# The copies of P transposed moved ahead in VectorE's order, from step 22 of each group

### What is the reference?

```python
# x: 16 x 128 x 1024, float32; 32 heads of 32, 8 key/value heads
q = (layernorm(x) @ Wq), k = (ctx @ Wk), v = (ctx @ Wv)      # split into heads
scores = einsum('bqhgd,bkhd->bhgqk', q, k) * scale
out = einsum('bhgqk,bkhd->bqhgd', softmax(scores), v)
x = x + tanh(g_xattn) * (out.reshape(b, s, EMBED) @ Wo)
y = layernorm(x)
x = x + tanh(g_ffn) * ((silu(y @ W_gate.T) * (y @ W_up.T)) @ W_down.T)
```

### What was edited?

In VectorE's loop over the steps of a group, the copy of P transposed of unit n - 3 stood last in each step. From step 22 on (UNITS is 32) it now stands right behind the reciprocal, ahead of what of Q, the splits of weight columns and rows, and the attention output falls in the same step. Steps 3 to 21 are as before. No instruction is added or left out.

```diff
@@ -1303,6 +1303,8 @@
                     if 1 <= n < UNITS + 1:
                         invert(g, n - 1)
 
+                    if UNITS - 10 <= n < UNITS + 3:
+                        pt_out(g, n - 3)
                     if n % 4 == 3 and n < UNITS - 8:
                         q_out(g, n // 4 + 2)
                     for i in COL_STEP:
@@ -1313,7 +1315,7 @@
                             split_wr(g, i)
                     if n >= 9 and n % 4 == 1:
                         o_out(g, (n - 9) // 4)
-                    if 3 <= n < UNITS + 3:
+                    if 3 <= n < UNITS - 10:
                         pt_out(g, n - 3)
```

### Where does the old version spend its time?

How to read it: one execution, slowest core, us unless ns; L and a number is a source line. 1 busy time by engine, 2 the same in 40 slices (tenths; PEclk the granted TensorE clock), 3 DMA queues, 4 the chain that set the end, 5 groups by cost and what they waited for, 6 DMA issues and landing times.

```text
span 1920.7 us, 27301 instructions
## 1 busy us (share of the span) xinstructions
PE 1891.1 (98%) x9312; PEld 1556.2 (81%) x9312; DVE 1246.5 (65%) x1718; ACT 821.2 (43%) x1949; POOL 848.2 (44%) x632
## 2 busy tenths in 40 slices
PE   7999999999999999999999999999999999999999
PEld 6878878877887888888888788888888888887887
DVE  6878787797787865555554667765555555545565
ACT  4763682674484533333332344443333333333333
POOL 1330340241144598888888311116666766630000
PEclk9999999999999999999999999999999999999999
DMA  5235317325325244454446866752332232267665
GB/s 206 89 123 178 99 48 252 101 69 209 117 62 204 104 159 152 164 177 161 165 152 217 276 224 214 243 189 78 112 106 100 91 118 101 88 208 242 219 222 183
DMA packets 125947, 298.76 MB, mean 156 GB/s; under 512 B 12704, under 2 KB 21920, under 8 KB 120480
## 3 DMA queue, kind: packets, MB, share of 16 engines
q1 hardware_dynamic: 125568, 297.06, 45.4%
q10 hardware_dynamic: 288, 0.52, 0.1%
HBM read 221.25 MB, written 71.57 MB: 152 GB/s over the span
## 4 chain that ended last, share of the span: by engine, by line
PE 79%; DVE 6%; ACT 6%; issue 3%; DMA 3%; POOL 2%; SPq 0%; POOLq 0%; DVEq 0%; ACTq 0%
PE ps L1592 25%; PE ps L1594 25%; PE ps L1593 25%; ACT pb L910 3%; DVE nmx L1212 1%; DVE pt L1224 1%; DMA xo<-x1d 1%; DMA raw<-ws 1%; PE ps L1642 1%; DVE qo_l L1193 1%; DVE qo_h L1193 1%; ACT wr_h L861 1%; PE ps L1653 1%; PE ps L1690 1%; DVE wc_l L1161 1%
## 5 line engine op out<-in xcount | busy, mean ns | idle before, releaser
L1592 PE MATMUL ps<-xop_h,w_h 128*128 128x512 f32 x1208 | 471.8, 391 | 0.0
L1594 PE MATMUL ps<-xop_h,w_l 128*128 128x512 f32 x1208 | 470.1, 389 | 0.0
L1593 PE MATMUL ps<-xop_l,w_h 128*128 128x512 f32 x1208 | 470.0, 389 | 0.0
L1161 DVE TENSOR_TENSOR bl<-raw,bh 128x1024 fp32r<-128x1024 f32 x154 | 198.3, 1295 | 146.5 <-ACT bh L861 146.4
L1594 PEld LDWEIGHTS ps<-xop_h,w_l 128*128 128x128 f32 x1208 | 226.8, 188 | 46.9
L1592 PEld LDWEIGHTS ps<-xop_h,w_h 128*128 128x128 f32 x1208 | 226.8, 188 | 46.7 <-DVE cc L1404 0.3
L1593 PEld LDWEIGHTS ps<-xop_l,w_h 128*128 128x128 f32 x1208 | 226.9, 188 | 46.3
L861 ACT ACTIVATE bh<-raw 128x1024 fp32r<-128x1024 f32 x154 | 163.1, 1061 | 234.2 <-PE ps L1594 212.9
L1161 DVE TENSOR_TENSOR w_l<-fraw,w_h 128x512 fp32r<-128x512 f32 x130 | 135.7, 1044 | 185.8 <-ACT w_h L861 185.8
L1592 PE MATMUL ps<-bh 128*128 128x512 f32 x616 | 244.9, 398 | 6.3 <-DVE xo L1495 3.5
L1594 PE MATMUL ps<-bh,bl 128*128 128x512 f32 x616 | 241.7, 392 | 0.0
(11 more groups left out here) (156 smaller groups left out, 3412.7 us busy)
## 6 DMA issues: line engine op xcount, KB each, us to landing
fraw<-in_wf SPq DMA_DIRECT2D x42, 1024.0 KB, 5.1
raw<-hs SPq DMA_DIRECT2D x154, 256.0 KB, 3.0
hs<-hsum SPq DMA_DIRECT2D x22, 1280.0 KB, 5.7
raw<-ws SPq DMA_DIRECT2D x110, 256.0 KB, 3.7
wc_raw<-in_wc SPq DMA_DIRECT2D x44, 512.0 KB, 4.5
dw<-in_wd SPq DMA_DIRECT2D x11, 1024.0 KB, 7.8
hs<-hb SPq DMA_DIRECT2D x44, 256.0 KB, 2.0
raw<-in_wd SPq DMA_DIRECT2D x44, 256.0 KB, 3.8
```

Of the source, the lines that this page charges most:

```text
L1161: return nc.vector.tensor_tensor(out, whole, hi.bitcast(F32), ALU.subtract)
L1592: pe.matmul(out, w_hi_, m_h, start=first, stop=False, skip_group_check=goes_on)
L1593: pe.matmul(out, w_hi_, m_l, start=False, stop=False, skip_group_check=goes_on)
L1594: return pe.matmul(out, w_lo_, m_h, start=False, stop=last, skip_group_check=goes_on)
```

### How fast was the old version?

| | before |
| --- | --- |
| median of 3 runs | 1922.78 us (1920.7 to 1924.53) |
| profiled execution | 1922.48 us, span 1920.7 us |
| TensorE busy | 1891.1 us, 98% |
| VectorE busy | 1246.5 us, 65% |
| ScalarE busy | 821.2 us, 43% |
| GpSimd busy | 848.2 us, 44% |
| matmuls, share of the chain that ended last | 79% |
| copies of P transposed, share of that chain | 1% |

### Did it help?

The change makes the kernel faster by a little over 0.2%.

The account below looks back on a forecast made before the run. It took TensorE, 98% busy, to bound the kernel. Waits shorter by 0.25 and 0.4 us made about 0.7 us a group, 2.8 us over four groups: 1922.78 - 2.8 = 1920.0 us, range 1916.5 to 1922.5.

Parts of the forecast that it names:

- within 0.2%: The case that the kernel's time changes by no more than 0.2% either way, given a chance of 0.67.
- TensorE's wait of 0.87 us for the copy at step 22: TensorE's transposes wait 0.87 us for VectorE's copy; with the copy in front they start at about 422.8.
- scores 25: TensorE's next scores, needing Q tile 7: TensorE meets the tile earlier and waits longer, so that first microsecond is not gained.
- Q tile 7: On VectorE, two copies ahead of it as before; it ended at 425.85 and would end at about 425.9.
- the row maximum of unit 24: VectorE's row maximum at 426.50, said to move up by the copy's 0.6 us.
- the wait of the next transposes for GpSimd: TensorE's transposes at 428.56, said to lose 0.25 us of waiting.
- the later wait of 0.91 us for GpSimd: Wait at 439.28 on the chain from row maximum to GpSimd, said to stay and shift with its inputs.
- the sum of 0.7 us a group: The gain claimed for each group in the attention part, about 0.7 us, over four groups 2.8 us.
- the transposes of unit 24: TensorE's transposes at 430.67, said to lose 0.4 us as the copy of 429.85 now stands ahead of the attention output.
- The predicted gain: 2.8 us over four groups, said to last to the end of the kernel.

### Why was the prediction wrong?

It forecast 1920.0 us, within 1916.5 to 1922.5, and "within 0.2%" as the likeliest case; the kernel took 1916.2 us, 4.6 us or 0.24% less than before by the ratio.

**The main cause.** VectorE runs in program order. In step 22 the split of a weight row, which waits 0.37 us for ScalarE, stood ahead of the copy of P transposed, and in step 25 the attention output, which waits 0.31 us for ScalarE, did. With the copy in front, VectorE works during those waits, and the row maxima behind come earlier, 0.6 us by step 22 and 0.4 us more by step 25. In step 22 the wait is not all of it: the split then starts 0.12 us later within the group but takes 1.71 us instead of 1.82, so it ends at the same moment (423.14 before, 421.20 after, which is 1.95 us ahead throughout), and the copy's 0.6 us are hidden whole; the last section takes up why. With the copy of step 22 alone moved, a group became 0.60 us shorter; with that of step 25 alone, 0.40 us; with both, 1.02 us, 4.08 us over four groups, which is the whole change (4.04 us). With those of steps 29, 33 and 34 moved instead, the groups became no shorter (under 0.05 us) and the time stayed (ratio 1.0003).

**Right:** that TensorE's wait of 0.87 us for the copy at step 22 would not be given back whole. It is gone, and scores 25 wait 0.77 us for Q tile 7 instead.

**Right, by a wrong count:** that Q tile 7 ends where it did. It ended at 425.85 before and at 423.88 after, 0.02 us earlier within the group. The prediction said that two copies stood ahead of it as before; before the change only the copy of step 22 did, that of step 23 came behind the tile. The copy of step 22, now hidden, gives 0.6 us, and that of step 23 takes them back.

**Right:** that the row maximum of unit 24 moves up by 0.6 us (0.63 us), that the wait of the next transposes for GpSimd goes (they take another 0.23 us, where 0.25 us was said), and that the later wait of 0.91 us for GpSimd stays and moves with its inputs (0.88 us).

**Wrong: the sum of 0.7 us a group.** The prediction said that the row maxima come 0.6 us earlier and that the last wait of the group hangs on the chain from row maximum to GpSimd. But it did not add along that chain. It added TensorE's waits behind scores 25, 0.25 and 0.4 us, with the gain up to scores 25 put at nothing. Along the chain the gain of step 25, 0.4 us, comes on top of the 0.6 us, and TensorE meets that chain at the transposes of unit 25. The rows there, first the kernel before, then the one after:

```profile
431.04 0.17 DVE L1217 RECIPROCAL rinv<-sums 128x4 f32<-128x4 f32 x1
431.29 1.04 POOL L709 TENSOR_TENSOR pb<-pb,rinv 128x512 f32<-128x512 f32 x1 [1.24 <-DVE rinv L1217]
432.39 0.66 PE L1642 MATMUL ps<-ident,pb 128*128 128x128 f32 x4
```

```profile
428.07 0.18 DVE L1217 RECIPROCAL rinv<-sums 128x4 f32<-128x4 f32 x1
428.33 1.04 POOL L709 TENSOR_TENSOR pb<-pb,rinv 128x512 f32<-128x512 f32 x1 [0.84 <-DVE rinv L1217]
429.43 0.66 PE L1644 MATMUL ps<-ident,pb 128*128 128x128 f32 x4
```

In both kernels the reciprocal releases GpSimd's product, and the transposes start 0.06 us behind the end of that product. Less the 1.95 us, all three are 1.01 or 1.02 us earlier: that, and not 0.7 us, is the gain of a group, 4.0 us instead of 2.8.

On TensorE's side the missing part shows at two places. One is scores 25, put at nothing, because the prediction took the end of Q tile 7 as what held them in both kernels. Before the change it did not. The rows of all engines of the kernel before at that place:

```profile
425.14 1.07 PE L1653 MATMUL ps<-pt,vc 128*32 128x256 f32 x16
...
425.16 0.69 DVE L1193 SCALAR_TENSOR_TENSOR qo_l<-ps,qo_l 64x512 fp32r<-64x512 f32 x1
...
426.14 0.19 PEld L1633 LDWEIGHTS ps<-kb_h,qo_h 128*128 128x128 f32 x1 [0.41 <-DVE qo_l L1193]
426.15 0.39 PE L1633 MATMUL ps<-kb_h,qo_h 128*128 128x256 f32 x1
```

The tile was ready at 425.85, and the scores started at 426.15, right behind the product with V, which itself stood behind the late transposes (1.01 us after the product's start; at the next such place, 433.67 to 434.67, it is 1.00 us). The releaser in brackets names the tile, but its end lies 0.3 us earlier. So these scores came 0.26 us earlier. The other place is the transposes of unit 24, put at 0.4 us and measured at 0.51 us. With the 0.23 us between them TensorE gained 0.26 + 0.23 + 0.51 = 1.00 us. The start of scores 25 does not set the gain of a group, though: with only the copies of steps 22 and 25 moved these scores came 0.84 us earlier, and the group was 1.02 us shorter all the same.

**Off in the base.** 1922.78 us was the median of three runs; over ten it was 1920.53 us, 2.25 us less. That is more than the 1.2 us that the sum lacks. The predicted gain taken off the median of ten gives 1917.7 us, inside the range, and the measured 1916.2 us lies under the range's lower end by 0.3 us.

**What stays open.** The attention part became 4.0 us shorter; the time fell by 4.6 us in the first comparison and by 5.6 us (a ratio of 0.9971) when the full change was run again. Each interval holds 4.0 us (0.9979), but the kernels with the copy of step 22, that of step 25, or both moved also lie 1.3 to 1.7 us lower than their shifts of 2.34, 1.55 and 4.08 us (1922.59 us times 0.0019, 0.0017 and 0.0029 is 3.7, 3.3 and 5.6 us). A part of it goes with TensorE's clock, as the last section shows, but not all: among runs with the same mean clock of 0.999 the kernel before took 1921.0 us on average (10 runs) and the full change 1915.6 us (11 runs), still 5.3 us apart; at 0.998 they are 4.4 us apart, and at 0.997 4.3 us. In the profiles a part lies ahead of anything that the change touches: the first row maximum of the kernel stands at 53.83 us before, at 53.85 and 53.00 us in the two profiles of the full change, and at 52.56 to 52.88 us with the copy of step 22, that of step 25, or both moved. That is one profile each, so whether it belongs to the kernels or to the single execution stays open.

### What carries over to other kernels?

In an in-order queue, find the instruction that waits for another engine and put one that is ready in front of it: what it gains is the time in which VectorE stood still or was held up, not the wait that TensorE had. To size it, add up the gains along the chain that the last wait of the busiest engine hangs on (here VectorE, then GpSimd, then TensorE), and not the waits that the busiest engine loses on the way; here a wait of 0.87 us that went away was met again one instruction later as one of 0.77 us. Before a releaser's end is taken as the limit, its end is compared with the start of the instruction: a gap of some tenths means that something else held it.

### What did the runs show of the hardware?

**VectorE's split beside GpSimd's product.** The split of a weight row, 128 x 1024, took 1.82 us before and 1.71 us after at step 22. A split of the same shape, of a weight column, took 1.21 us at 444.49 in the same group of the kernel before, with no product of GpSimd beside it. In both cases GpSimd's product with two SBUF inputs was running when it began (421.03 to 422.07 before, 419.08 to 420.12 after). The Trainium skill, "SBUF — State Buffer", section "Who interferes with whom", says that a VectorE instruction with two SBUF inputs contends with a GpSimd instruction that reads SBUF, and calls the port pair that the two share an exclusive lock. If the split, which came second, got nothing done until the product ended, it would end at GpSimd's end plus 1.21 us, at 423.28 and 421.33; the trace has 423.14 and 421.20, so it agrees within 0.15 us. This is why the split of step 22 could start 0.12 us later within the group and end no later: in both kernels it ended 1.07 or 1.08 us behind GpSimd's product.

**TensorE's clock behind a wait in the feed-forward part.** Near 1095 us, in the feed-forward part, TensorE waits 3.5 us for VectorE, which itself waits for the load of a tile that it adds the product to (`xo`), in every kernel here. During this wait or within 1 us behind it the granted clock falls from 1.00 to 0.50 (2.4 to 1.2 GHz) for a while. Windows of TensorE in the kernel before, then after; the columns are us, TensorE busy (its products), granted clock, DMA share and GB/s:

```profile
1094.00:1096.00 2.00, 0.80 (x4) 1.00 1.04 385
1096.00:1098.00 2.00, 0.00 (x0) 0.79 1.06 390
1098.00:1100.00 2.00, 1.72 (x4) 0.50 0.74 271
1100.00:1102.00 2.00, 2.00 (x6) 0.50 0.13 40
1102.00:1104.00 2.00, 2.00 (x6) 0.50 0.91 325
1104.00:1106.00 2.00, 2.00 (x10) 1.00 0.72 201
```

```profile
1092.00:1094.00 2.00, 0.06 (x1) 1.00 1.05 386
1094.00:1096.00 2.00, 2.00 (x5) 0.52 0.56 204
1096.00:1098.00 2.00, 2.00 (x8) 0.63 0.30 31
1098.00:1100.00 2.00, 2.00 (x10) 1.00 0.82 305
```

Before, TensorE starts again at 1098.28 us and works at half clock until 1104 us, 5.7 us. After, the two windows at 0.52 and 0.63 hold 1.9 and 1.5 us of it (2 us times 0.48 and 0.37, over 0.5), 3.4 us in all. At half clock half the work is done, so the 2.3 us less are worth 1.2 us by estimate. At a later wait, near 1740 us, the clock fell in the profile before, where TensorE waited 2.0 us, and did not in the one after, where it waited 2.9 us, so the length of the wait alone does not decide. The outcome differs from run to run of one kernel: 10 of the 41 runs of the kernel before that stand beside the experiments had a mean clock of 0.999, and so had 29 of the 47 runs of the kernels whose groups got shorter. The 18 runs of the full change took 1915.6 us on average at 0.999 and 1918.8 us at 0.997 (11 and 3 runs). The 41 runs of the kernel before took 1921.0 and 1923.0 us at these two clocks. So the clock can account for about 1 us of what lies beyond the attention part: 29 of 47 against 10 of 41 is a share larger by 0.37, and 0.37 of these differences, 3.2 and 2.1 us, is 1.2 and 0.8 us by estimate. That a mean clock of 0.999 is more frequent where the attention part ends earlier is seen; its cause was not tested.
